# Deep pipeline with a new order of its steps: scores two steps behind, weighted sum three, clamp of the norms on GpSimd

**Trace summary.** The page is one execution under the profiler, slowest core; times in us unless marked ns, Lnnn a source line. Parts: engine busy times, 40 slices in busy tenths (PEclk is TensorE's granted clock), DMA queues, the critical chain, the costliest instruction groups (busy, mean ns, idle before and its releaser), DMA issues.

```text
span 5834.4 us, 147107 instructions
## 1 busy us (share of the span) xinstructions
PE 4697.9 (81%) x66028; PEld 2682.4 (46%) x66028; DVE 3743.9 (64%) x4537; ACT 2325.0 (40%) x2527; POOL 3022.5 (52%) x1329
## 2 busy tenths in 40 slices
PE   6997699765688888888888886578888888888887
PEld 3443333332355555555555553245555555555554
DVE  5465366324477777777777764477777777777774
ACT  1341244341244444444444442244444444444443
POOL 0010000000577777777777760287777777777772
PEclk7797799766799999899989987589999999999998
DMA  2000000000010111111111111011111111111110
GB/s 63 1 1 0 0 1 1 0 0 0 30 28 23 48 26 28 39 29 45 24 43 26 26 25 46 0 29 26 25 45 26 45 25 44 26 45 25 26 25 22
DMA packets 78095, 144.44 MB, mean 25 GB/s; under 512 B 18728, under 2 KB 24944, under 8 KB 75824
## 3 DMA queue, kind: packets, MB, share of 16 engines
q1 hardware_dynamic: 77488, 135.23, 9.0%
HBM read 39.75 MB, written 1.05 MB: 7 GB/s over the span
## 4 chain that ended last, share of the span: by engine, by line
PE 52%; issue 21%; DVE 14%; ACT 7%; POOL 6%; DMA 0%; SPq 0%; DVEq 0%; POOLq 0%
PE psum L1031 13%; PE psum L1093 6%; PE psum L1081 5%; PE psum L1062 5%; PE psum L1000 5%; DVE arena L1296 4%; PE psum L1014 3%; ACT arena L1186 3%; PE psum L1048 3%; DVE arena L1309 3%; DVE arena L1305 3%; POOL arena L1409 2%; PE psum L524 2%; POOL arena L1411 2%; PE psum L1130 2%
## 5 line engine op out<-in xcount | busy, mean ns | idle before, releaser
L1409 POOL TENSOR_TENSOR arena<-arena,minus_half 128x16 f32<-128x16 f32 x384 | 1124.5, 2928 | 975.8 <-DVE arena L1298 972.8
L1414 POOL TENSOR_TENSOR arena<-arena 128x1024 f32<-128x1024 f32 x384 | 889.1, 2315 | 30.1
L1411 POOL TENSOR_TENSOR arena<-arena 128x1024 f32<-128x1024 f32 x384 | 903.5, 2353 | 0.0
L1186 ACT ACTIVATE arena<-psum 128x1024 f32<-128x1024 f32 x384 | 393.3, 1024 | 1044.1 <-PE psum L1031 1043.9
L1296 DVE TENSOR_REDUCE arena<-arena 128x16 f32<-128x1024 f32 x384 | 467.0, 1216 | 470.6 <-ACT arena L1186 468.7
L1031 PE MATMUL psum<-deep_wqkv,arena 128*128 128x512 f32 x768 | 455.2, 723 | 249.2 <-DVE arena L1309 240.0
L1031 PE MATMUL psum<-arena 128*128 128x512 f32 x768 | 422.0, 676 | 185.6 <-DVE arena L1309 183.5
L1048 PEld LDWEIGHTS psum<-w_ident,arena 128*128 128x128 f32 x3072 | 399.3, 152 | 253.6 <-issue 249.3
L1424 POOL MEMSET arena<- 128x33 f32 x4 | 0.4, 127 | 992.4 <-DVE std L1643 992.4
L1288 DVE TENSOR_TENSOR arena<-arena 128x1024 f32<-128x1024 f32 x192 | 491.7, 2561 | 6.6
L1305 DVE TENSOR_TENSOR arena<-psum,arena 128x1024 f32<-128x1024 f32 x384 | 467.5, 1218 | 0.0
(11 more groups left out here) (256 smaller groups left out, 7782.2 us busy)
## 6 DMA issues: line engine op xcount, KB each, us to landing
arena<-arena SPq DMA_DIRECT2D x672, 128.0 KB, 2.4
deep_wqkv<-in_deep_wqkv SPq DMA_DIRECT2D x6, 1536.0 KB, 7.2
arena<-in_deep_wqkv SPq DMA_DIRECT2D x6, 1536.0 KB, 6.9
arena<-arena SPq DMA_DIRECT2D x96, 64.0 KB, 2.0
deep_wo<-in_deep_wo SPq DMA_DIRECT2D x6, 512.0 KB, 7.5
arena<-in_deep_wo SPq DMA_DIRECT2D x6, 512.0 KB, 7.5
deep_w<-in_deep_w SPq DMA_DIRECT2D x6, 341.0 KB, 7.6
arena<-in_deep_w SPq DMA_DIRECT2D x6, 341.0 KB, 7.6
```

The costliest lines, as they stand in the source:

```text
L1186: nc.scalar.activation(qk_sq[:, HALVES[half], :], qk_half, ACT.Square).then_inc(de.deep_qk_squared, 1)
L1409: nc.gpsimd.tensor_tensor(h_inv[a % 2][:, hs], h_sum[a % 2][:, hs], minus_half[:, :], ALU.pow).then_inc(de.deep_inv_ready, 1)
L1411: nc.gpsimd.tensor_tensor(dst[:, hs, :], dst[:, hs, :], turned[:, hs, :], ALU.add).then_inc(de.deep_summed, 1)
L1414: nc.gpsimd.tensor_tensor(dst[:, hs, :], dst[:, hs, :], over(h_inv[a % 2][:, hs], [P, LHEADS, LD]), ALU.mult).then_inc(de.deep_roped, 1)
```

**Starting point.**

| what | value |
|---|---|
| median of three runs | 5850.63 us (5849.75 to 5853.7) |
| the profiled execution | 5836.1 us, span 5834.4 us |
| mean granted TensorE clock | 0.869 |
| PE busy | 4697.9 us, 81% |
| DVE busy | 3743.9 us, 64% |
| POOL (GpSimd) busy | 3022.5 us, 52% |
| ACT busy | 2325.0 us, 40% |
| chain that ended last | PE 52%, issue 21%, DVE 14%, ACT 7%, POOL 6% |

**Reference program.**

```python
def attn_layer(x, Wqkv, qs, ksc, Wo):            # 16 heads of 64, windows of 32
    q, k, v = jnp.split(x @ Wqkv, 3, -1)
    q = l2norm(q) * qs                           # t / max(norm(t), 1e-12), over the 64 of a head
    k = l2norm(k) * ksc
    q = q * cos * scale + rotate_half(q) * sin * scale
    k = k * cos * inv + rotate_half(k) * sin * inv
    # each window of 32 sees itself and the one before
    sim = jnp.where(mask, -big, jnp.einsum('bhwie,bhwje->bhwij', bq, bk2) * 8.0)
    out = jnp.einsum('bhwij,bhwje->bhwie', jax.nn.softmax(sim, -1), bv2)
    return out @ Wo

def ffn_layer(x, g, bln, W1, b1, W2, b2):        # inner width 341
    xn = (x - mu) / jnp.sqrt(var + 1e-05) * g + bln
    a, gate = jnp.split(xn @ W1 + b1, 2, -1)
    return a * jax.nn.gelu(gate, approximate=False) @ W2 + b2

for i in range(6):
    x = attn_layer(shift_tokens(x), ...) + x
    x = ffn_layer(shift_tokens(x), ...) + x
```

**Change tried.** The loops of PE, ACT, DVE and GpSimd in the deep stage get a new order. Scores of a tile come two steps behind its q and k products, and its weighted sum three (before four and five). The values of tile `s-2` are computed before the second half of q and k and copied ahead of the exponential. On DVE the two rope products come before the reduction of the squares; max and subtract are separate functions, as are row sum and divide. The clamp of the norms moves from DVE to GpSimd, where the addition of the rope products of q goes ahead of clamp and power. The LayerNorm of a unit moves to `t == 0`, gates and GELU to `t == 1`, the down product to `t == 2`, and the output product is cut into three pairs at `t == 2` and five at `t == 3`, of the block before. The down product writes bank 7 in place of bank 6. The loop ends one step earlier.

```diff
-        LAST = 4 * (UNITS + 2)
+        LAST = 4 * (UNITS - 1) + 11
...
+        WO_FIRST = 3
...
         def deep_pe(pe, c):
             for s in range(LAST + 1):
                 n, t = s // TILES, s % TILES
-                if 0 <= s - 4 < ALL:
-                    scores_pe(pe, c, s - 4)
-                if t == 2 and 0 <= n - 2 < UNITS:
-                    mean_pe(pe, c, n - 2)
-                if 0 <= s - 5 < ALL:
-                    probs_turn_pe(pe, c, s - 5, s)
-                if t == 3 and 0 <= n - 2 < UNITS:
-                    gate_pe(pe, c, n - 2, 0)
-                    gate_pe(pe, c, n - 2, 1)
+                ending, begun = 0 <= n - 2 < UNITS, 0 <= n - 1 < UNITS
                 if s < ALL:
                     qk_pe(pe, c, s, 0)
+                if t == 0 and ending:
+                    mean_pe(pe, c, n - 2)
+                if t == 1 and ending:
+                    gate_pe(pe, c, n - 2, 0)
                 if 0 <= s - 1 < ALL:
-                    turn_pe(pe, c, s - 1, 0, s)
-                if t == 0 and 0 <= n - 3 < UNITS:
-                    down_pe(pe, c, n - 3)
-                if t == 1 and 0 <= n - 2 < UNITS:
-                    wo_pe(pe, c, n - 2)
-                if t == 3 and 0 <= n - 2 < UNITS:
+                    turn_pe(pe, c, s - 1, 0)
+                if 0 <= s - 2 < ALL:
+                    scores_pe(pe, c, s - 2)
+                if t == 2 and ending:
+                    a_pe(pe, c, n - 2, 2)
+                if 0 <= s - 2 < ALL:
+                    value_pe(pe, c, s - 2)
+                if t == 0 and ending:
+                    var_pe(pe, c, n - 2)
+                if s < ALL:
+                    qk_pe(pe, c, s, 1)
+                if t == 3 and begun:
+                    wo_rest_pe(pe, c, n - 1)
+                if t == 1 and ending:
+                    gate_pe(pe, c, n - 2, 1)
+                if 0 <= s - 1 < ALL:
+                    turn_pe(pe, c, s - 1, 1)
+                if 0 <= s - 3 < ALL:
+                    mix_pe(pe, c, s - 3)
+                if t == 1 and ending:
                     gate_pe(pe, c, n - 2, 2)
                     a_pe(pe, c, n - 2, 0)
-                if s < ALL:
-                    qk_pe(pe, c, s, 1)
-                if t == 3 and 0 <= n - 2 < UNITS:
+                if t == 2 and ending:
+                    down_pe(pe, c, n - 2)
+                if t == 0 and ending:
+                    spread_pe(pe, c, n - 2)
+                if t == 2 and begun:
+                    wo_first_pe(pe, c, n - 1)
+                if 0 <= s - 2 < ALL:
+                    probs_turn_pe(pe, c, s - 2)
+                if t == 1 and ending:
                     a_pe(pe, c, n - 2, 1)
...
         def deep_act(act, c):
...
+                if t == 1 and ending:
                     affine_act(act, c, n - 2)
-                if 0 <= s - 5 < ALL:
-                    probs_act(act, c, s - 5)
+                if 0 <= s - 3 < ALL:
+                    probs_act(act, c, s - 3)
+                if s < ALL:
+                    square_act(act, c, s, 0)
+                if 0 <= s - 1 < ALL:
+                    turn_act(act, c, s - 1, 0)
+                if t == 0 and ending:
                     ln_square_act(act, c, n - 2)
+                if 0 <= s - 2 < ALL:
+                    value_act(act, c, s - 2)
+                    exp_act(act, c, s - 2)
+                if s < ALL:
+                    square_act(act, c, s, 1)
+                if t == 1 and ending:
                     gelu_act(act, c, n - 2, 0)
                     gelu_act(act, c, n - 2, 1)
...
                 if 0 <= s - 1 < ALL:
                     turn_act(act, c, s - 1, 1)
+                if t == 1 and ending:
+                    gelu_act(act, c, n - 2, 2)
+                if 0 <= s - 3 < ALL:
+                    o_act(act, c, s - 3)
...
         def deep_dve(dve, c):
...
+                if t == 3 and ending:
+                    end_dve(dve, c, n - 2)
                 if s < ALL:
+                    parts_dve(dve, c, s, 0)
+                if 0 <= s - 2 < ALL:
+                    max_dve(dve, c, s - 2)
+                if t == 2 and ending:
+                    hidden_dve(dve, c, n - 2, 1)
+                if 0 <= s - 2 < ALL:
+                    less_max_dve(dve, c, s - 2)
                 if s < ALL:
+                    squares_dve(dve, c, s, 0)
+                if t == 2 and ending:
+                    hidden_dve(dve, c, n - 2, 2)
+                if 0 <= s - 2 < ALL:
+                    row_sum_dve(dve, c, s - 2)
+                if t == 0 and ending:
                     var_dve(dve, c, n - 2)
+                if 0 <= s - 2 < ALL:
+                    divide_dve(dve, c, s - 2)
+                if s < ALL:
+                    parts_dve(dve, c, s, 1)
                 if t == 2 and 2 <= n + 1 < UNITS:
                     shift_dve(dve, c, n + 1)
+                if t == 0 and ending:
                     scale_dve(dve, c, n - 2)
+                if t == 3 and begun:
+                    attn_dve(dve, c, n - 1)
+                if s < ALL:
+                    squares_dve(dve, c, s, 1)
+                if t == 3 and begun:
+                    centre_dve(dve, c, n - 1)
+                if t == 1 and ending:
+                    hidden_dve(dve, c, n - 2, 0)
...
+        def rope_inv_pool(pool, c, a, half):
+            i, hs = c * ALL + a, HALVES[half]
+            pool.wait_ge(de.deep_sq_summed, 2 * i + half + 1)
+            nc.gpsimd.tensor_scalar(h_inv[a % 2][:, hs], h_sum[a % 2][:, hs], NORM_FLOOR, None, ALU.max).then_inc(de.deep_clamped, 1)
             pool.wait_ge(de.deep_clamped, 2 * i + half + 1)
-            nc.gpsimd.tensor_tensor(h_inv[a % 2][:, hs], h_sum[a % 2][:, hs], minus_half[:, :], ALU.pow).then_inc(de.deep_inv_ready, 1)
-            pool.wait_ge(de.deep_rope_parts, 4 * i + 2 * half + 2)
-            nc.gpsimd.tensor_tensor(dst[:, hs, :], dst[:, hs, :], turned[:, hs, :], ALU.add).then_inc(de.deep_summed, 1)
+            nc.gpsimd.tensor_tensor(h_inv[a % 2][:, hs], h_inv[a % 2][:, hs], minus_half[:, :], ALU.pow).then_inc(de.deep_inv_ready, 1)
...
         def deep_pool(pool, c, u):
...
                 if s < ALL:
-                    rope_pool(pool, c, s, 0)
-                    rope_pool(pool, c, s, 1)
-                if t == 2 and 0 <= n - 2 < UNITS:
+                    rope_sum_pool(pool, c, s, 0)
+                if t == 0 and 0 <= n - 2 < UNITS:
                     rstd_pool(pool, c, n - 2)
+                if s < ALL:
+                    rope_inv_pool(pool, c, s, 0)
+                    rope_scale_pool(pool, c, s, 0)
+                    rope_inv_pool(pool, c, s, 1)
+                    rope_sum_pool(pool, c, s, 1)
+                    rope_scale_pool(pool, c, s, 1)
```

More of the change, by code:

```diff
@@ L989, in scores_pe @@
                 pe.wait_ge(de.deep_o_kept, i - 1)
+            elif j == 1:
+                pe.wait_ge(de.deep_less_max, i)
             for jj in range(WPT):
@@ L1004, in scores_pe, with probs_turn_pe @@
             last.then_inc(de.deep_scores_ready, 1)
-        def probs_turn_pe(pe, c, j, s):
+        def probs_turn_pe(pe, c, j):
             i = c * ALL + j
             pe.wait_ge(de.deep_probs_ready, i + 1)
-            if s < ALL + 3:
-                pe.wait_ge(de.deep_v_kept, c * ALL + s - 2)
+            if j + 1 < ALL:
+                pe.wait_ge(de.deep_turn_kept, 2 * (i + 2))
             else:
-                pe.wait_ge(de.deep_probs_kept, i)
+                pe.wait_ge(de.deep_v_kept, i + 1)
             for m in range(PAIRS):
@@ L1033, in qk_pe, with turn_pe @@
             last.then_inc(de.deep_qk_ready, 1)
-        def turn_pe(pe, c, a, half, s):
+        def turn_pe(pe, c, a, half):
             i = c * ALL + a
             pe.wait_ge(de.deep_roped, 2 * i + half + 1)
-            if half == 1:
+            if half == 1 and a >= 1:
+                pe.wait_ge(de.deep_v_kept, i)
+            elif half == 1:
                 pe.wait_ge(de.deep_turn_kept, 2 * i + 1)
[L1040 to L1044, removed]
+            elif a >= 2:
+                pe.wait_ge(de.deep_probs_kept, i - 1)
+            elif a == 1:
                 pe.wait_ge(de.deep_turn_kept, 2 * i)
@@ L1050, in turn_pe, with value_pe @@
             last.then_inc(de.deep_turned, 1)
[L1052 to L1055, removed]
+        def value_pe(pe, c, a):
+            i, unit_, t = c * ALL + a, a // TILES, a % TILES
+            if a + 1 < ALL:
+                pe.wait_ge(de.deep_turn_kept, 2 * i + 3)
             else:
-                pe.wait_ge(de.deep_probs_kept, c * ALL + s - 4)
+                pe.wait_ge(de.deep_probs_kept, i)
             vw = layer_of(unit_).wqkv[:, 2 * INNER:3 * INNER].rearrange("c (p r d) -> c r p d", r=2, d=LD)
@@ L1084, in mix_pe, with wo_first_pe @@
             last.then_inc(de.deep_pv_done, 1)
-        def wo_pe(pe, c, m):
+        WO_FIRST = 3
+        def wo_first_pe(pe, c, m):
             g_ = c * UNITS + m
@@ L1089, in wo_pe, with wo_rest_pe @@
```

(75 more changed lines are left out.)

23 lines of the change are left out of this document (removed).

**Effect.** Run time went down by 11.9%.

The changed kernel takes 5151.03 us (median of four runs, 5142.91 to 5160.27) against 5850.19 us: a ratio of 0.8806 (0.8790 to 0.8822), 699 us faster. The predicted 5410 us and its range of 5200 to 5640 us are both too slow.

The account below looks back on a forecast made before the run. The prediction took GpSimd, at 16.0 us, as the floor of the plain step. Batches of 74 instead of 83 us saved 430 us over 48, to 5420; a shorter drain saved 10 more: 5410 us, range 5200 to 5640.

Parts of the forecast that it names:

- These 71 us, and 3 for queueing among in-order engines, give 74: Deep stage: four steps sum to 71 us, queueing adds 3, so a batch takes 74 us instead of 83.
- the four were put at 16.5, 17.5, 19.5 and 17.5 us: Deep-stage steps: LayerNorm 16.5 us; gates and GELU 17.5; down product and first third of output product 19.5; its rest 17.5.
- The LayerNorm behind k's work on GpSimd: Longest step, 26.5 us: LayerNorm's 0.99 us power follows k's power, add and scale, and PE awaits it before spreading rstd.
- GpSimd as the floor, 16.0 us a step: Deep stage: GpSimd's 15.2 us plus two clamps make 16.0 us a step, so the plain step gains nothing.
- The clamp on GpSimd: Deep stage: the clamp leaves the rope products' way; two clamps of 0.4 us each add to GpSimd's step.
- The rope products ahead of the reductions: VectorE in the deep stage: reductions move out of the way of the rope products; no separate size given.
- Spreading the feed-forward over the steps: Deep stage: feed-forward work is spread over all four steps of a batch; no separate size given.
- The danger that was feared: Deep stage: exponential, divide and GpSimd waits add 3.5 us to three of four steps, 504 us, giving about 5915 us.
- The shorter drain: The drain gets shorter, worth some 10 us, taking 5420 us to 5410.

**Why the prediction was wrong.**

The change made the kernel faster by 699 us, from 5850 to 5151 us, because PE, the busiest engine, no longer stands still for the others: in a batch of the deep stage (four steps, 48 batches) its idle time falls from 12.8 to 2.8 us. As it no longer stands still its clock stays at the full level, which takes its busy time from 70.2 to 66.1 us. Two waits made up that idle time. PE waited for VectorE's rope products of one half of q and k before it could compute the next half, 7.6 us in that batch, 423.5 us in the whole old kernel and 28.4 in the new one; and it waited for the LayerNorm's power on GpSimd, 5.0 us in that batch, 218.1 us in the whole old kernel and 36.8 in the new one. Of the parts that were run alone the power's place is worth most, 4.5%. The forecast had the direction and that mechanism; its size was 5410 us, and the range did not hold the result.

- **The step that failed: "These 71 us, and 3 for queueing among in-order engines, give 74".** This sum for a batch was too long: it takes 68.9 us, and the 5.1 us make 245 us over 48 batches, of the 259 us by which the forecast missed. The term that it put at nothing is the clock. The prediction took PE's busy time, 70.2 us a batch, from the trace of before, where the granted clock was 0.94, and the measured batch of 68.9 us is shorter than that: at a clock of 1.00 PE is busy for 66.1 us. So of the 5.1 us, 4.2 are PE's busy time. The other 1.0 is idle time: 74 us leave PE 3.8 us beside its 70.2, and it stood idle for 2.8. Step by step, the four were put at 16.5, 17.5, 19.5 and 17.5 us and last 15.2, 18.7, 18.9 and 16.2, so that the 71 us were 2.1 too many and the 3 us on top of them did not appear. How each of the four was reached the prediction doesn't say.
- **The clock.** A PE that waits loses twice: in the old kernel, behind an idle time of 3.96 us, the four matmuls of a k product took 3.26 us at a granted clock of 0.59, and in the new one such four take 2.0 us at 1.00. The granted clock of a batch rose from 0.94 to 1.00, and the 4.2 us make 199 us in all. 1.00 is the upper of the two levels, 2.4 GHz; below it part of a stretch ran at 1.2. This is what the Trainium skill tells in "TensorE: Matmul & The Clock Gate", section "HAM oscillation — how this bites in real kernels": repeated waits bring the slower clock back again and again, so that work after each starts slow; the trace agrees, with the 0.59.
- **The LayerNorm behind k's work on GpSimd.** The prediction named this serial path in the longest step, rightly. In the old kernel, with this one move alone, the time was 5584 us (ratio 0.9552). In the new kernel with the LayerNorm's power put back behind k's work, and VectorE's scaling with it, the single run took 5687 instead of 5151 us, PE waiting 597 us for the power.
- **GpSimd as the floor, 16.0 us a step.** This term was mis-sized and its role was wrong. The scale fell from 2315 to 1911 ns, so that GpSimd's own work in a step is 2 times (2.95 + 2.37 + 1.91 + 0.40) = 15.3 us. The divide on VectorE had held about half of the scales up, as is told below. The two clamps were put at 0.4 us each, and that their mean is 0.40 is luck: half of them take 0.25 us or less, others up to 1.30, while the estimate came from the fixed part of a power. Nor does this work set the time. The shortest step, which was to gain nothing by it, fell from 16.0 to 14.6 us in the old kernel with nothing but the rope products moved ahead of the reductions; and with the clamps of the new kernel given back to VectorE, GpSimd had 133 us less to do and the kernel was no faster (0.8839 against 0.8806). PE is busy for 66.1 of the 68.9 us of a batch, which makes it the likely floor; no run took work from it. GpSimd is close behind, busy for 62.2 us.
- **The clamp on GpSimd** was counted as more work for the engine at the floor, and as out of the way of the rope products. What it gives depends on the rest. With rope products ahead of the reductions, VectorE's clamp falls beside GpSimd's add, and its mean goes from 197 to 1316 ns. The old kernel with LayerNorm and rope order changed took 5529 us, and with the clamp moved as well 5369 us (ratios 0.9461 and 0.9190). In the new kernel the clamp's place is worth some 0.3%, not clear of the noise. In the old kernel with nothing else changed it was not tried.
- **The rope products ahead of the reductions** were named as a gain. Alone they gave nothing (ratio 1.0003), together with the LayerNorm's move 0.9%, and undone on VectorE in the new kernel they cost 1.0%.
- **Spreading the feed-forward over the steps** was named as a gain too, and two runs that undo parts of the spreading show none. With the last matmul of the ungated half and two of the three hidden products back in the step of the gates the new kernel took 5124 us, with the output product in one piece 5146 us, neither clearly different from 5151. The gates and the down product were not moved.
- **The danger that was feared**, exponential and divide close behind the scores and GpSimd waiting for the squares, did not eat the gain: VectorE's row sum waits 75.7 us for the exponential in the whole kernel and GpSimd's clamps 245.5 us for the sums of squares, where 504 us were put into the time.
- **The shorter drain** was put at 10 us. Of the 699 us, 677 lie in the 48 batches and 22 outside them, which no run divides further.

In sum, of the 11.9%, taken in this order: 4.5% by the LayerNorm's place, 0.9% by the rope order on top of it, 2.7% by the clamp on top of both. In another order the shares would be others, as the rope order and the clamp show. The last 3.8% (225 us) belong to the rest of the new order: scores and weighted sum two steps nearer, values ahead of the exponential, and PE's and VectorE's order with it. The traces point to PE's order. In the old kernel with these three moves PE still waited 218.8 us for rope products, because between the q product and the k product it had only a turn of 1.0 us to do; the changed kernel puts scores and values there, 3.4 us of work, and 28.4 us of that wait are left. None of these was run alone, so the share of each stays open.

**What to carry to other kernels.**

Look at each in-order queue for a short instruction that another engine needs soon and that stands behind longer ones: moving one power of 1 us was worth 4.5%. Single moves don't add up: one was worth nothing until another wait was gone, so a move that brings nothing alone may be tried again after the next. And where the change takes waits away from PE, its busy time from the trace of before is no lower bound: here it fell from 70.2 to 66.1 us a batch, as the granted clock rose from 0.94 to 1.00.

**What the runs showed of the hardware.**

VectorE and GpSimd shut each other out for some pairs of instructions. In the kernel before, the divide (VectorE, two inputs from SBUF) ran beside add and scale of GpSimd; first the group, then the timeline (start, length, engine):

```profile
L1288 DVE TENSOR_TENSOR arena<-arena 128x1024 f32<-128x1024 f32 x192 | 491.7, 2561 | 6.6
```

```profile
4511.80 2.34 POOL L1411 TENSOR_TENSOR arena<-arena 128x1024 f32<-128x1024 f32 x1
...
4512.55 2.67 DVE L1288 TENSOR_TENSOR arena<-arena 128x1024 f32<-128x1024 f32 x1
4514.23 2.76 POOL L1414 TENSOR_TENSOR arena<-arena 128x1024 f32<-128x1024 f32 x1
```

The divide ends at 4515.22, 1.1 us behind the add's end at 4514.14, and alone it takes 1.22; the scale ends at 4516.99, 1.8 us behind the divide, and alone it takes 1.90. By these times each did its work when the other was done. In the changed kernel half of the divides take 1.23 us or less, and their mean is 1572 ns. Here one falls beside the power:

```profile
4377.20 2.93 POOL L1446 TENSOR_TENSOR arena<-arena,minus_half 128x16 f32<-128x16 f32 x1
...
4377.60 1.22 DVE L1308 TENSOR_TENSOR arena<-arena 128x1024 f32<-128x1024 f32 x1
```

The Trainium skill says so in "SBUF — State Buffer", section "Who interferes with whom": a VectorE instruction with two inputs in SBUF and a GpSimd instruction that reads SBUF take the same ports, and the later one is blocked; the trace agrees for add and scale. It does not for the power, 16 columns in 2.93 us: a divide that began 0.4 us into it took its usual 1.22 us. The other way round the power does wait. In the old kernel with the LayerNorm's power, the rope order and the clamp moved, one that began 0.16 us after a divide took 3.86 us:

```profile
4562.53 1.23 DVE L1288 TENSOR_TENSOR arena<-arena 128x1024 f32<-128x1024 f32 x1
4562.69 3.86 POOL L1411 TENSOR_TENSOR arena<-arena,minus_half 128x16 f32<-128x16 f32 x1
```

A power may thus need the ports only for its short read at the start; the two cases fit that, and no run tests it.

The smallest instruction can be the one that waits: the clamp of 128x16 elements on VectorE went from 0.2 to 1.3 us in the mean without any change to itself, when the rope order put it beside GpSimd's add of 2.35 us.
